# Where transfers stand in SyncE's order: ones rows, token-row values, head blocks, a prefetched chunk and a table of maxima in a five-phase attention and experts kernel

## The chip, the cores and the metric

The kernel runs on one core of a Trainium2 chip. The metric is the device time of the program in microseconds. Before the change three runs gave a median of 3088.19 us (3088.03 to 3088.95). The profiled execution took 3105.57 us, with a span of 3104.0 us.

## The reference

The input x is 4 sequences of 2048 tokens of width 256. It is normalised to xn, and the output is x plus two branches of xn plus routed experts:

```
x  = L0_attn_x                      # [4, 2048, 256]
xn = layernorm(x)
out = x + attn(xn) + ffn(xn)
# attn: per token, softmax over 16 x 16 head-head scores (Q, K roped, heads of 16)
#       score = einsum('bsid,bsjd->bsij', Q, K) / 4;  out = softmax(score) @ V
# ffn:  y = xn + causal attention(rmsnorm(xn)) over the sequence, 16 heads of 16, @ Wo
#       y + moe(rmsnorm(y)): top 2 of 8 experts, hidden width 512, silu
```

So there are two kinds of attention. The sequence attention is causal and runs over 2048 keys for each of 4 x 16 heads. The head-head attention works inside each token, between its 16 heads; the kernel calls its pieces "head blocks" (64 blocks of 128 tokens).

## The kernel before

The program has five phases, each a block of five engine programs with a barrier between blocks. Work on an engine runs in the written order, and so do the transfers issued by one engine's queue.

**Phase 1, project** (0 to 430 us): 16 chunks of 512 tokens (4 sequences, that is batches, of 4 chunks). TensorE makes queries, keys and values; VectorE, ScalarE and GpSimd split queries and keys in three bf16 parts; SyncE stores all results to DRAM. `load_part` (line 78) loads one of 26 parts of a unit: 24 of query and key rows, 2 of values. During batch 1 SyncE loads unit 0, during batches 2 and 3 unit 1 (`load_beside`). Values lie in DRAM per group of 4 heads, `v_padded[b, g, token, 128]`, so a chunk is stored by four transfers with 512-byte rows (line 369). Each keys tile also needs rows of ones, which meet the rows of negated maxima in the queries tile; `set_ones` (line 101) sends them, for both units together 8 transfers, at the end of phase 1 (line 343).

**Phase 2, attend** (430 to 2019 us): 16 units, each 4 heads of one sequence. A unit has 40 steps (query chunk c of 512, key tile kt of 128; lines 725 on). In a step TensorE scores two halves (`scores(n, s, i, u)`, u = 0, 1), ScalarE takes the exponentials (line 1071), and TensorE multiplies the probabilities of two steps before with the values (`values`, line 1152). The softmax needs row maxima beforehand: while unit n is attended, the maxima of unit n+1 are found. TensorE writes score pieces in a ring of three PSUM banks (line 158), 72 pairs of pieces per unit, and VectorE reduces each piece (line 1013, 144 reductions per unit). How many pairs go in each step is set by `ISSUED`, from shares of estimated cost; in a step half of them stand after the second `scores` and half after `values`. At about step 34 the maxima of the next unit are complete. VectorE splits the negated maxima in two bf16 rows and SyncE stores them in the queries tile (`store_neg_rows`, line 97). The first scores of unit n+1 wait for that (`pe.wait_ge(neg_stored, 64 * (n + 1))`).

SyncE's program in a unit is a loop over i, which loads parts of unit n+2 for i under 13, waiting for step 2i of the unit before each pair of parts. For i of 13 and up it waits for no step. Other transfers are put in at fixed i: attention results `store_o` (line 839) for chunks 0, 1, 2 at i = 3, 7, 13; `store_values` (line 130: the quotients of unit n-2, 512 KB) at i = 14; `load_values` (lines 124 and 125: 8 transfers of unit n-1, behind a wait for the landing of the store before) at i = 15; `store_neg_rows(n + 1)` after the loop.

GpSimd meanwhile does half of the head blocks, two per unit: `score_heads` (lines 921 to 929), `shift_heads` (line 935, behind VectorE's `head_maxima`, line 1040, which VectorE has in front of steps 12 and 14), `weigh_heads` (lines 942 to 961, behind ScalarE's exponentials in front of steps 14 and 16). It issues their transfers itself: a store (line 964) and a load (line 910) after each block. It also multiplies raw sums by inverses (`divide`, line 975). The order in unit n is: shift 2n, shift 2n+1, weigh 2n, weigh 2n+1, score 2n+2, score 2n+3, divide n-1.

**Phase 3, route** (2019 to 2280 us): output projection, residual, top-2 routing for 16 chunks, and scatter of the rows by expert (line 1404). It begins with loads of the weights and of the chunks (line 1312), and with the inverse, product and store for the last unit of phase 2. GpSimd has `divide` of that unit (line 1394) in front of everything else, and SyncE has a chain of waits for it in front of the first `store_res`. **Phase 4, experts** and **phase 5, combine** fill the rest.

## Time and profile before

| what | value |
| --- | --- |
| median of 3 runs | 3088.19 us |
| profiled execution / its span | 3105.57 us / 3104.0 us |
| TensorE busy | 2541.4 us (82%) |
| VectorE busy | 2341.3 us (75%) |
| GpSimd busy | 2252.2 us (73%) |
| ScalarE busy | 1544.4 us (50%) |
| phase 1 / 2 / 3 / 4 / 5 | 430 / 1589 / 261 / 632 / 192 us |

The shares of an engine are means over phases with different limits, so they say little of what an edit in one phase is worth. The phases are found by their lines in the timeline. In the rows below PE is TensorE, PEld its weight loads, DVE VectorE, ACT ScalarE, POOL GpSimd, SP SyncE, and a "q" behind the name is the engine's queue of DMA issues. A timeline row gives the start, the length, the engine, the line and the tiles; in brackets stands how long the engine had been idle and which instruction ended that.

### The profile page before, as it was taken

The page shows a single profiled execution, that of the slowest core. Times are in us where ns is not written, and L with a number is a line of the kernel's source. Part 1 is how long each engine was busy: PE and PEld are TensorE (multiplying, and loading weights), DVE is VectorE, ACT ScalarE, POOL GpSimd, SP SyncE. Part 2 cuts the span into 40 slices and gives each one's busy share as a digit, 9 for nine tenths or more (in the row PEclk, how much of TensorE's full clock was granted, in tenths as well). Part 3 has the DMA queues.
Part 4 walks back from the last instruction along what each step waited for, and adds up shares of the span by engine and source line. Part 5 has one row for each costly group of instructions (what it writes and reads, how often), then busy time and mean ns, then how long its engine had stood idle before and what let it go on. Part 6 is the DMA issues. An engine that isn't in the chain of part 4 may idle for free. (4 is left out here: it accounts for less than half of the span.)

```text
span 3104.0 us, 60116 instructions
## 1 busy us (share of the span) xinstructions
PE 2541.4 (82%) x21392; PEld 1305.4 (42%) x21392; DVE 2341.3 (75%) x3764; ACT 1544.4 (50%) x2314; POOL 2252.2 (73%) x1218
## 2 busy tenths in 40 slices
PE   7998968999999999999999999757759888889400
PEld 4544433333333333333333332146647777777400
DVE  4567759888898888988889885035549999999243
ACT  2322236767776767776777777612224444444100
POOL 5443349898989899999989899837736666666476
PEclk9999989999999999999999999967679999999755
DMA  6886542323233232322233211167567666666675
GB/s 191 275 260 210 168 143 56 84 52 83 81 87 76 61 84 78 87 69 70 82 85 86 57 57 42 37 218 244 187 216 213 205 205 204 206 208 211 214 235 187
DMA packets 346973, 435.67 MB, mean 140 GB/s; under 512 B 40858, under 2 KB 276860, under 8 KB 346748
## 3 DMA queue, kind: packets, MB, share of 16 engines
q1 hardware_dynamic: 300796, 350.81, 38.3%
q0 software_dynamic: 17920, 54.55, 5.3%
q10 hardware_dynamic: 28032, 27.27, 2.5%
q8 instruction: 147, 2.41, 0.3%
q14 instruction: 78, 0.64, 0.1%
HBM read 273.43 MB, written 158.47 MB: 139 GB/s over the span
## 5 line engine op out<-in xcount | busy, mean ns | idle before, releaser
L1013 DVE TENSOR_REDUCE p_piece_max<-p_ring 128x1 f32<-128x512 f32 (+3 forms) x2160 | 1281.7, 653 | 186.5 <-PE p_ring L158 97.5
L1071 ACT ACTIVATE p_probs<-p_st 128x1024 f32<-128x1024 f32 (+3 forms) x1280 | 1076.7, 894 | 451.5 <-PE p_st L1134 238.7
L1134 PE MATMUL p_st<-unit_q,unit_k 64*128 64x512 bf16 (+3 forms) x3520 | 417.4, 348 | 27.0 <-SPq L865 17.3
L1152 PE MATMUL p_pv<-p_probs,unit_vg 128*32 128x512 f32 (+3 forms) x3520 | 412.1, 545 | 0.0
L1759 POOL TENSOR_TENSOR p_pv<-p_pr,p_qkv 128x4096 f32<-128x4096 f32 x32 | 347.8, 10868 | 36.3 <-ACT p_pr L1857 35.6
L942 POOL TENSOR_TENSOR p_terms<-p_head_p,p_head_in 128x4096 f32<-128x4096 f32 x32 | 347.8, 10868 | 0.3
L158 PE MATMUL p_ring<-unit_k,unit_q 64*128 64x512 bf16 (+3 forms) x1600 | 272.9, 354 | 69.0 <-DVE p_piece_max L1013 68.6
L1930 PE MATMUL p_y_ps<-p_w,p_hid 128*128 128x256 f32 x1152 | 276.4, 395 | 30.0 <-ACT p_hid L1870 30.0
L921 POOL TENSOR_TENSOR p_terms<-p_head_in 128x4096 f32<-128x4096 f32 x32 | 283.0, 8844 | 7.0 <-POOL p_head_s L929 4.4
L948 POOL TENSOR_TENSOR p_terms<-p_terms 128x2048 f32<-128x2048 f32 (+2 forms) x96 | 252.6, 2631 | 17.1 <-POOL p_terms L948 11.4
L926 POOL TENSOR_TENSOR p_terms<-p_terms 128x2048 f32<-128x2048 f32 (+2 forms) x96 | 252.2, 2627 | 17.2 <-POOL p_terms L926 11.5
L1917 PE MATMUL p_hid_ps<-p_rT,p_w 128*128 128x256 f32 x1152 | 262.1, 381 | 2.2 <-issue 1.8
L1930 PEld LDWEIGHTS p_y_ps<-p_w,p_hid 128*128 128x128 f32 x1152 | 222.2, 198 | 67.0 <-ACT p_hid L1870 37.0
L158 PEld LDWEIGHTS p_ring<-unit_k,unit_q 64*128 64x128 bf16 x1600 | 71.9, 93 | 402.9 <-DVE p_piece_max L1013 388.6
L1917 PEld LDWEIGHTS p_hid_ps<-p_rT,p_w 128*128 128x128 f32 x1152 | 219.5, 191 | 33.5 <-issue 3.4
L1134 PEld LDWEIGHTS p_st<-unit_q,unit_k 64*128 64x128 bf16 x3520 | 142.1, 95 | 207.5 <-ACT p_probs L1071 105.8
L1989 POOL DMA_INDIRECT p_ye<-expert_rows,p_pos x128 | 133.7, 1045 | 79.4 <-issue 78.8
L1152 PE MATMUL p_pv<-p_probs,p_vg 128*32 128x512 f32 (+3 forms) x1600 | 188.0, 547 | 0.0
L1134 PE MATMUL p_st<-p_q,p_k 34*128 34x512 bf16 (+7 forms) x1600 | 187.8, 347 | 0.1
L1404 POOL DMA_INDIRECT sorted_rows<-p_th,p_pos x128 | 130.2, 1017 | 50.4 <-issue 35.7
L1767 POOL DMA_DIRECT2D attn_rows<-p_oh x32 | 18.6, 582 | 198.3 <-DVE p_oh L1820 194.1
L158 PE MATMUL p_ring<-p_k,p_q 64*128 64x512 bf16 (+3 forms) x800 | 135.8, 352 | 32.1 <-DVE p_piece_max L1013 32.0
(188 smaller groups left out, 3678.8 us busy)
## 6 DMA issues: line engine op xcount, KB each, us to landing
p_w<-ffn_w SPq DMA_DIRECT2D x144, 512.0 KB, 5.3
qk_parts<-p_parts SPq DMA_DIRECT2D x64, 384.0 KB, 3.5
head_qkv<-p_heads SPq DMA_DIRECT2D x16, 1536.0 KB, 6.4
p_rows<-sorted_rows SPq DMA_DIRECT2D x72, 256.0 KB, 4.1
expert_rows<-p_y ACTq DMA_DIRECT2D x72, 256.0 KB, 5.6
unit_q<-qk_parts SPq DMA_DIRECT2D x132, 128.0 KB, 3.2
unit_k<-qk_parts SPq DMA_DIRECT2D x132, 128.0 KB, 3.7
p_x<-attn_x SPq DMA_DIRECT2D x32, 512.0 KB, 5.4
```

The lines of the kernel that those rows point to most:

```text
L158: last[half] = nc.tensor.matmul(banks[half][:, k * width:(k + 1) * width], q6[rows, h + k, i * P:(i + 1) * P], k6[rows, h + k, pc * CT:pc ...
L921: step(nc.gpsimd.tensor_tensor(terms[:, :, :, :], head_in[:, u, 0, :, :].unsqueeze(2).to_broadcast([P, H, H, DH]), head_in[:, u, 1, :, :]. ...
L926: step(nc.gpsimd.tensor_tensor(terms[:, :, :, 0:width], terms[:, :, :, 0:width], terms[:, :, :, width:2 * width], ALU.add), before + 2 + k)
L942: step(nc.gpsimd.tensor_tensor(terms[:, :, :, :], head_p[:, u, :, :].unsqueeze(2).to_broadcast([P, H, DH, H]), head_in[:, u, 2, :, :].rear ...
L948: step(nc.gpsimd.tensor_tensor(terms[:, :, :, 0:width], terms[:, :, :, 0:width], terms[:, :, :, width:2 * width], ALU.add), before + 2 + k)
L1013: nc.vector.tensor_reduce(piece_max[:, n % 2, h:h + heads, i, pc], ring_ps[g % RING][:, 0:heads * width].rearrange("p (h k) -> p h k", h=h ...
L1071: nc.scalar.activation(probs[:, 2 * turn_of(s, i) + u, :, 0:width], st_ps[u][:, :, 0:width], ACT.Exp).then_inc(probs_done, 1)
L1134: last = nc.tensor.matmul(st_ps[u][:, half, 0:width], k6[s][rows, PAIR * second + u, kt * P:(kt + 1) * P], q6[s][rows, PAIR * second + u, ...
L1152: last = nc.tensor.matmul(pv_ps[hh * VW:(hh + 1) * VW, skip:CT], vg[s][:, kt, hh * VW:(hh + 1) * VW], probs[:, 2 * turn_of(s, i) + hh % PA ...
L1759: nc.gpsimd.tensor_tensor(pv[:, u, :, :, :], pr[:, u, :, :].unsqueeze(2).to_broadcast([P, H, DH, H]), qkv[:, u, 2, :].rearrange("p (j d) - ...
L1917: last = nc.tensor.matmul(hid_ps[i][:, f * ROW_TILE:(f + 1) * ROW_TILE], w1[:, u, k, (2 * i + f) * P:(2 * i + f + 1) * P], rT[:, k, :], st ...
L1930: last = nc.tensor.matmul(y_ps[t][:, 0:D], hid[:, f, t * P:(t + 1) * P], w2[:, u, f, :], start=f == 0, stop=f == FB - 1)
```

## The change

What the edits do, in program order:

- **Ones rows**: the 8 transfers of `set_ones` for units 0 and 1 move from the end of phase 1 to the front of its second chunk. The loads of unit 1 end two spots earlier.
- **Values as token rows**: a chunk's values are stored by one transfer with 2 KB rows. `load_part` reads 512-byte pieces from them, 2 KB apart.
- **Head blocks by SyncE**: the stores and loads of head blocks go from GpSimd's program to SyncE's, at i = 7 and i = 14 of its loop over a unit; the store waits for the block of that same unit.
- **Table of maxima**: three counts per step (after the first `scores`, after the second, after `values`) take the place of the shares of estimated cost.
- **First chunk of routing**: three loads and the output weights are issued at the end of phase 2, in tiles that both phases keep. Phase 3 loads chunks 1 and 2 before the sums of the last unit. The waits for stores at the end of phase 2 go into phase 3. GpSimd takes the root of chunks 0 and 1 ahead of `divide`, and VectorE takes the reciprocal after these chunks.
- The identity of phase 1 is kept, so phases 3 and 4 don't make their own.

```diff
+def rows_of(v_units):
+    return v_units.rearrange("u t v -> (u t v)").rearrange("(b t x) -> b t x", b=B, t=S)
...
-                for g in range(NG):
-                    sp.dma_start(v_dram[b, g, c * CT:(c + 1) * CT, :].rearrange("(t p) v -> p t v", p=P),
-                                 vx[:, s, :, g * HG:(g + 1) * HG, :].rearrange("p t h v -> p t (h v)")
-                                 ).then_inc(vx_stored[s], 16)
+                sp.dma_start(v_rows[b, c * CT:(c + 1) * CT, :].rearrange("(t p) x -> p t x", p=P),
+                             vx[:, s, :, :, :].rearrange("p t h v -> p t (h v)")).then_inc(vx_stored[s], 16)
             for b in range(B):
                 for c in range(NC):
+                    if b == 0 and c == 1:
+                        wait_apart(sp, consts, 7, apart)
+                        for _, k6_u, _ in units:
+                            set_ones(sp, k6_u, ones, next_loaded)
...
+    FIRST_UNIT = """
+        101 001 011 101 010 011 011 011 111 011 011 110 100 110 100 111 011 111 111 011
+        011 111 011 011 110 101 011 111 011 101 111 011 111 011 001 011 011 011 011 001"""
+    OTHER_UNITS = """
+        100 100 010 101 011 010 011 011 011 111 011 010 011 010 010 111 011 011 011 011
+        011 011 011 011 010 101 011 011 011 011 011 011 011 011 011 011 011 010 101 001"""
...
+        HEADS_STORED_AT = (7, 14)
...
+            def load_heads(m, u):
+                wait_apart(sp, head_done, m + 1, apart)
+                sp.dma_start(head_in[:, u, :, :, :].rearrange("p i h d -> p (i h d)"), head_qkv[m]).then_inc(head_loaded[u], 16)
+
+            def store_heads(m, u):
+                wait_apart(sp, head_done, 2 + m + 1, apart)
+                sp.dma_start(attn_rows[m], head_o[:, u, :, :].rearrange("p h d -> p (h d)")).then_inc(head_stored[u], 16)
...
                     if n and i == 2:
                         load_sums(n - 1)
+                    if i in HEADS_STORED_AT:
+                        u = HEADS_STORED_AT.index(i)
+                        store_heads(2 * n + u, u)
+                        if n + 1 < UNITS:
+                            load_heads(2 * n + 2 + u, u)
                     for c in range(NC - 1):
                         if i == (LAST[c] + LAG + 2) // 2:
                             store_o(n, c)
...
+            sp.dma_start(wo[:, :, :], w["ffn_Wo"].rearrange("(k p) n -> p k n", p=P)).then_inc(wo_loaded, 16)
+            sp.dma_start(first_oT[:, :, :], o_v[0, 0]).then_inc(first_loaded, 16)
+            sp.dma_start(first_xn[:, :, :], xn_v[0, 0]).then_inc(first_loaded, 16)
+            sp.dma_start(first_x[:, :, :], x_v[0, 0]).then_inc(first_loaded, 16)
             store_o(UNITS - 1, NC - 1)
             store_values(UNITS - 2)
-            for slot in range(2):
-                wait_apart(sp, o_stored[slot], N_STORE_O * (1 + NC // 2 * UNITS), apart)
-            wait_apart(sp, quotient_steps, QUOTIENT_STORED * (UNITS - 1), apart)
...
+                    ends = [min(TOTAL, done + sum(spots_of(n)[i][:k + 1])) for k in range(3)]
                     scores(n, s, i, 0)
+                    maxima(done, ends[0])
                     scores(n, s, i, 1)
-                    done, upto = before_step(n, i), ISSUED[n][i]
-                    cut = done + (upto - done + 1) // 2
-                    maxima(done, cut)
+                    maxima(ends[0], ends[1])
                     if i >= LAG:
                         values(n, s, i - LAG)
-                    maxima(cut, upto)
+                    maxima(ends[1], ends[2])
...
+            load(0, 1)
...
+            load(0, 2)
+            for slot in range(2):
+                wait_apart(sp, o_stored[slot], N_STORE_O * (1 + NC // 2 * UNITS), apart)
+            gather_sums(sp, sums, sums_of, UNITS - 1, last_inverse)
+            load(0, 3)
...
+            inverse_rms(0)
+            inverse_rms(1)
             wait_apart(pool, last_quotient, RAW_LANDED, apart)
             nc.gpsimd.tensor_tensor(raw[:, :], raw[:, :], spread[:, :], ALU.mult).then_inc(last_quotient, 1)
-            inverse_rms(0)
-            inverse_rms(1)
```

## Rows read from the trace of the kernel before

**Rows 1.** Busy time in three stretches (us, engines, granted clock, DMA share, GB/s):

```profile
0.00:430.00 430.00, 368.92 (x1313) 189.93 (x1313) 265.12 (x537) 110.29 (x273) 174.81 (x227) 0.97 0.70 220
430.00:2019.00 1589.00, 1459.21 (x16623) 509.17 (x16623) 1308.97 (x2252) 1116.40 (x1376) 1421.20 (x627) 0.99 0.26 71
2019.00:2280.00 261.00, 155.72 (x864) 131.55 (x864) 129.52 (x575) 46.53 (x176) 155.52 (x171) 0.69 0.67 218
```

**Rows 2.** Timeline of SyncE's queue, end of phase 1 (start us, length us, instruction):

```profile
412.02 5.49 SPq L106 DMA_DIRECT2D unit_k<-ones  x8
417.63 0.38 SPq L317 DMA_DIRECT2D qk_parts<-p_parts  x1
...
421.38 4.44 SPq L369 DMA_DIRECT2D v_padded<-p_vx  x4
```

**Rows 3.** Groups of instructions, 640 to 1920 us (busy, mean ns, idle before):

```profile
L1013 DVE TENSOR_REDUCE p_piece_max<-p_ring 128x1 f32<-128x512 f32 (+3 forms) x1854 | 1100.8, 654 | 145.3 <-PE p_ring L158 86.3 <-PE p_ring L145 51.4
```

**Rows 4.** Timeline of TensorE: first scores of units 0, 6 and 7:

```profile
430.27 1.04 PE L1134 MATMUL p_st<-unit_q,unit_k 64*128 64x512 bf16 x4 [17.34 <-SPq L865]
...
1037.04 0.61 PE L1134 MATMUL p_st<-unit_q,unit_k 64*128 64x512 bf16 x4
...
1135.05 0.61 PE L1134 MATMUL p_st<-unit_q,unit_k 64*128 64x512 bf16 x4
```

**Rows 5.** Timeline of GpSimd, unit 5 and start of unit 6:

```profile
971.15 0.62 POOL L935 TENSOR_TENSOR p_head_s<-p_head_s,p_head_max 128x256 f32<-128x256 f32 x1 [2.85 <-DVE p_head_max L1040]
...
998.58 0.63 POOL L964 DMA_DIRECT2D attn_rows<-p_head_o  x1 [0.77 <-POOL p_head_o L961]
...
999.78 10.85 POOL L942 TENSOR_TENSOR p_terms<-p_head_p,p_head_in 128x4096 f32<-128x4096 f32 x1
...
1025.18 0.62 POOL L961 TENSOR_TENSOR p_head_o<-p_head_o,p_head_inv 128x256 f32<-128x256 f32 x1 [0.18 <-POOL p_head_o L960]
...
1070.72 0.62 POOL L935 TENSOR_TENSOR p_head_s<-p_head_s,p_head_max 128x256 f32<-128x256 f32 x1 [3.25 <-DVE p_head_max L1040]
```

**Rows 6.** Timeline of SyncE's queue, second half of unit 6:

```profile
1099.18 2.28 SPq L839 DMA_DIRECT2D o_with_sums<-p_pv_sb  x4
1101.58 0.60 SPq L130 DMA_DIRECT2D o_heads<-p_raw  x1
1111.51 0.31 SPq L124 DMA_DIRECT2D p_raw<-o_with_sums  x1
...
1115.55 0.54 SPq L125 DMA_DIRECT2D p_spread<-o_inverse_sums  x1
1125.46 0.54 SPq L97 DMA_DIRECT2D unit_q<-p_neg_hi  x1
...
1127.31 0.61 SPq L97 DMA_DIRECT2D unit_q<-p_neg_lo  x1
```

**Rows 7.** DMA issues (KB, median us to landing); last row: line 130, o_heads<-p_raw:

```profile
unit_q<-p_neg_lo SPq DMA_DIRECT2D x22, 8.0 KB, 2.4
...
DMA to landing us min/median/max: 2.6/9.7/10.1
```

**Rows 8.** Busy time in short stretches around two stalls, columns as Rows 1:

```profile
675.40:678.80 3.40, 3.40 (x24) 0.92 (x24) 1.94 (x4) 0.20 (x1) 3.40 (x1) 0.58 0.02 5
...
1952.00:1958.80 6.80, 4.61 (x24) 0.79 (x24) 0.00 (x0) 4.54 (x7) 6.75 (x4) 0.54 0.04 13
```

**Rows 9.** Timeline of ScalarE in unit 15:

```profile
1952.81 0.42 ACT L1078 ACTIVATE p_head_p<-p_head_s 128x256 f32<-128x256 f32 x1 [4.57 <-POOL p_head_s L935]
```

**Rows 10.** Timeline, start of phase 3:

```profile
2018.90 1.70 SPq L113 DMA_DIRECT2D p_sums<-o_with_sums  x4
...
2051.86 2.34 POOL L1394 TENSOR_TENSOR p_raw<-p_raw,p_spread 128x1024 f32<-128x1024 f32 x1 [31.16 <-DMA p_spread<-o_inverse_sums]
...
2057.09 0.40 SPq L1333 DMA_DIRECT2D res<-p_res  x1
...
2074.96 1.33 POOL L1404 DMA_INDIRECT sorted_rows<-p_th,p_pos  x1 [0.18 <-issue]
```

More of the change, by code:

```diff
@@ L726, in phase2_attend, with spots_of @@
     LAG = 2
[L728 removed]
     TOTAL = N_PAIR * (UNITS - 1)
[L730 to L745 removed]
+    FIRST_UNIT = """
[4 more added lines that the diff above has]
+        011 011 011 011 010 101 011 011 011 011 011 011 011 011 011 011 011 010 101 001"""
+    SPOTS = [[[int(k) for k in step] for step in unit.split()] for unit in (FIRST_UNIT, OTHER_UNITS)]
+    assert all(len(unit) == N_STEP for unit in SPOTS)
+    def spots_of(n):
+        return SPOTS[1 if n else 0]
+    ISSUED = [[0] * N_STEP for _ in range(UNITS)]
+    count = 0
+    for n in range(UNITS):
+        for i in range(N_STEP):
+            count = ISSUED[n][i] = min(TOTAL, count + sum(spots_of(n)[i]))
+    assert all(ISSUED[n][N_STEP - 7] >= N_PAIR * (n + 1) for n in range(UNITS - 1))
     NEGATED_AT = [min(N_PAIR * u + 1, TOTAL) for u in range(1, UNITS)]
@@ L750, in before_step @@
         return ISSUED[n][i - 1] if i else ISSUED[n - 1][N_STEP - 1] if n else 0
-    with SHARED["until_attended"], ExitStack() as ctx:
+    x_v, xn_v, w = SHARED["chunks"]
+    o_v = o.rearrange("(b k g) d (c t) -> b c (g d) k t", b=B, k=KD, c=NC)
+    v_rows = rows_of(v_units)
+    with ExitStack() as ctx:
         sb = lambda name, shape, dt=F32: ctx.enter_context(nc.sbuf_tensor(name, shape, dt))
         sem = lambda name: ctx.enter_context(nc.semaphore(name))
+        keep_sem = lambda name: SHARED["stack"].enter_context(nc.semaphore(name))
+        keep = lambda name, shape: SHARED["stack"].enter_context(nc.sbuf_tensor(name, shape, F32, side="right"))
+        first_x, first_xn = keep("first_x", [P, TT, D]), keep("first_xn", [P, TT, D])
+        first_oT, wo = keep("first_oT", [P, KD, CT]), keep("wo", [P, KD, D])
+        SHARED["first"] = (first_x, first_xn, first_oT, wo)
         ident, ident_b, mask_q, mask_k, ones = SHARED["consts"]
@@ L865, in _ @@
             sp.sem_inc(neg_stored, 64)
+            for u in range(2):
+                load_heads(u, u)
             set_ones(sp, k6[2], ones, ones_set)
@@ L995, in _ @@
             divide(UNITS - 2)
-            for u in range(2):
-                wait_apart(pool, head_stored[u], 16 * UNITS, apart)
         @block.vector
@@ L1330, in _ @@
             wait_apart(sp, last_quotient, QUOTIENT_STORED, apart)
+            wait_apart(sp, quotients_before, QUOTIENT_STORED * (UNITS - 1), apart)
+            for u in range(2):
+                wait_apart(sp, head_stored[u], 16 * UNITS, apart)
             def store_res(b, c):
@@ L1415, in _ @@
             dve.wait_ge(chain, 1)
-            dve.wait_ge(last_inverse, SUMS_LANDED)
-            nc.vector.reciprocal(inverse[:, :], sums[:, :]).then_inc(last_inverse, 1)
             dve.wait_ge(small_loaded, 32)
@@ L1451, in _ @@
                 scale_rms(0, c, c)
+            dve.wait_ge(last_inverse, SUMS_LANDED)
+            nc.vector.reciprocal(inverse[:, :], sums[:, :]).then_inc(last_inverse, 1)
             def body(b, c, n, ahead):
```

113 lines of the change are left out of this document (40 added, 73 removed).

## The prediction, made before the changed kernel ran

> **What bounds the kernel now.** I read the busy time by stretch first. Phase 2 is half of the span; there TensorE is busy 1459 of 1589 us, GpSimd 1421, VectorE 1309, and the DMA share is only 0.26 [rows 1]. So three engines are near their limit and bandwidth is free: phase 2 is a matter of order. In phase 1 and 3 the DMA share is 0.70 and 0.67.
>
> Next the groups between 640 and 1920 us, 13 units. VectorE's maxima take 1100.8 us and have 145.3 us of idle time in front, all ended by TensorE [rows 3]: 11.2 us per unit in which no piece is ready. That is the most that a better placing of pieces can give. A unit lasts 1135.05 - 1037.04 = 98.0 us from first scores to first scores [rows 4].
>
> Then GpSimd's timeline. From one `shift` of the odd block to the next are 99.6 us, of which 3.25 are a wait for VectorE's head maximum [rows 5]: GpSimd's own round is 96.3 us, so it is right behind. Its product of the even block ends at 998.58 - 0.77 = 997.81, and the next block begins at 999.78: 1.97 us for a store, a load and the wait ahead of them, twice per unit. Last SyncE's queue in the second half of a unit: result store at 1099.18, quotient store 1101.58, eight loads 1111.51 to 1116.09, negated maxima 1125.46 to 1127.92 [rows 6]. The next unit starts at 1135.05, so that chain has about 5 us to spare today (landing 2.4 us, [rows 7]). This slack is what I watch.
>
> **Ones rows and values, phase 1.** At the end SyncE spends 5.49 us on eight ones transfers ahead of the last parts store, and 4.44 us on four values stores, the last thing in the phase [rows 2]. The first go, of the second three quarters go: 5.5 + 3.3 = -8.8 us, as what follows (landing, barrier, first scores at 430.27) keeps its length [rows 2, 4]. The ones are issued in the second chunk instead, 5.5 us of SyncE's time; each chunk gives back 3.3 us by the single store, and TensorE is the busy engine of the phase (368.9 of 430 us [rows 1]), so I take 0 there, at most +5.5. The shorter issues may help where SyncE is late: 0 to -5. The reads of values stay 512-byte pieces, hidden in phase 2's DMA share: 0, not over 0.5 us a unit. Range of the part -14 to -3.
>
> **Table.** 72 pairs per unit as before, 82 in the first. In whole-width steps both put one pair after the second scores and one after `values`; it is the narrow diagonal steps that change. Four groups of them stand in a unit, so of the 11.2 us about 2.8 belong to each. In steps 10 and 11, and again in 22 and 23, the old count is 1 and then 0, and the new one 2, 1 and 2, 2: these two groups no longer run dry, which would be 5.6 us; the other two hardly change. I take 5; bounds 0 and 11.2, and 1 lost should the new places be worse. Alone that would make a unit about 93 us.
>
> **Head blocks.** GpSimd loses 2 x 1.97 = 3.9 us a unit: its round falls to 92.4 us and would permit those 93. But the transfers are now in SyncE's order, and there is the step that I think decides. At i = 14 SyncE waits for the odd block *of the same unit*. Behind that wait stand, in order: its store, a load, the quotient store, a wait for that to land, eight loads of raw sums, and only then the negated maxima of the next unit, for which the first scores wait.
>
> When is the odd block done? VectorE has its maximum in front of step 14; the old table and the new one both have 23 pairs before that step, so I keep the old time: 1070.72 - 1037.04 = 33.7 us after the unit's first scores [rows 4, 5]. From that `shift` to the end of the odd block are 1025.80 - 971.15 = 54.65 us, now less 1.97 [rows 5]. Sum 86.4 us. It can't be hidden: GpSimd needs this time whatever the others do. (The wait at i = 7, for the even block, ends some 26 us earlier and delays only loads for two units ahead and a result store that is not needed before the unit's end: 0.)
>
> From there, each from its row:
> - store and load of head blocks, 0.63 + 0.55 and 0.15 of waking: 1.3, to 87.7 us
> - quotient store to landing: 2.6 to 9.7 us [rows 7]. The 9.7 is the median behind a result store issued directly ahead [rows 6]; that one is now 20 us earlier, and 0.5 MB of head blocks stand in front instead. I take 4.5, nearer to the undisturbed row: 92.2
> - eight loads: 1116.09 - 1111.51 = 4.6 [rows 6]: 96.8
> - four stores of negated maxima, last issued 1.9 us after the first, 2.4 us landing [rows 6, 7]: 101.2
>
> At the low end (2.6) it is 99.3, at the high end (9.7) 106.4. All are above the 98.0 of now. TensorE would run dry near 93 us and stand 8 us. The trace has a shorter stall: ScalarE, and TensorE behind it, waited 4.57 us for GpSimd in unit 15, and in the 6.8 us after 1952.0 the granted clock was 0.54, the level of 1.2 GHz, where it had been at 2.4 [rows 8, 9]. A dip of 3.4 us as at 675.4 also leaves TensorE fully busy at 0.58 [rows 8], so about half its length is lost, 1.7 us; I add 1.8: a unit of 103.0 us.
>
> The Trainium skill's page "TensorE: Matmul & The Clock Gate", section "HAM oscillation — how this bites in real kernels", says the same of a recurring wait: each one re-throttles the array and its cost is paid each time, not once. Without that term units would be 101.2 us and the prediction 3098.
>
> The chain holds for the starts of units 3 to 15: 13 x (103.0 - 98.0) = +65 us. Unit 2's start has no quotient store before it: 87.7 + 4.6 + 1.9 + 2.4 = 96.6, -1.4 us. Unit 0 to 1 has neither, and gets the table's gain, -4 (0 to -8). In unit 15 no maxima are left; GpSimd arrives with time in hand, which takes away the 4.57 us wait [rows 9], but the last product now waits for SyncE's quotient chain behind the last block: 0, between -5 and +5. The barrier that no longer waits for stores is in this.
>
> **First chunk of routing.** Phase 3 starts at 2018.90; GpSimd sits 31.16 us for the last unit's sums and multiplies at 2051.86, then come the first residual store at 2057.09 and the first scatter at 2074.96, 56.1 us after the start [rows 10]. After the change chunks 0 and 1 are ready by then. The chain through sums, inverse and product stays about 33 us long (its gather is later, its other loads earlier), plus 2.3 of product, and GpSimd has it still in front of the first scatter: scatter 0 at some 37 us. Chunk 2 needs the first residual store, which stands behind the chain, so the second scatter gains a little less. I take -18 us, between -24 and -8; identities and weights are in it.
>
> **Sum.** -8.8 - 4 - 1.4 + 65 + 0 - 18 = +32.8 us. The profiled execution's 3105.6 becomes 3138.4. The runs' median lies 17.4 us below the profiled execution, and I carry that over: 3121 us.
>
> **Rivals.**
> - *Chain at its floor.* The quotient lands in 2.6 us and the clock stays up: units of 99.3, 13 x 1.3 = +17, sum -15: 3073. The row of the undisturbed store speaks for it [rows 7], the half megabyte ahead of it against. Up to units of 101 it reaches 3095.
> - *SyncE's chain is not last; the table pays.* The other side: if the odd block were done early enough, units are held by GpSimd's round of 92.4 us or by the table at 93: 14 x -5 = -70, with -8.8 and -18: about 2991, up to 3040 for half the gain. For it speaks only that the ends of the old unit had slack [rows 6]; against it the 86.4 us, which has no free term. It decides from a block done before 78 us on.
> - *Quotient lands as late as now.* 9.7 us: units of 106.4 + 1.8, 13 x 10.2 = +133, sum +101: 3189. For it speaks that 13 of 16 such stores took about that [rows 7]; against it that all of these stood behind a result store. The skill's page "DMA: Bandwidth & Descriptors", section "Queues, rings and completion order", says that each DMA engine takes its ring in order and that a semaphore's increment lands only after earlier writes of that engine; by that the 9.7 us belong to the store ahead, and the landing goes down when it is gone.
> - *Phase 3 gives nothing*, since its DMA share of 0.67 [rows 1] hides it: +18 on any of these.
>
> **Chances.** Forecast (units 101.5 to 105.5, 3095 to 3150) 0.52; floor 0.18; table pays 0.13; late landing 0.17. 0.2% (6 us) is what a measurement of this kernel can tell from no change. Faster takes the table case and half of the floor: 0.23; same 0.07; slower 0.70. The range 3070 to 3172 leaves out the table case and part of the late landing; the likeliest case by itself has 3095 to 3150.
>
> **What would show it.** In the trace after: first scores of units 3 to 15 released by SyncE's stores of negated maxima, 101 to 105 us apart, VectorE and TensorE both idle before them; SyncE waiting for GpSimd's line 961 at the two head stores; the quotient store's landing at 3 to 6 us; granted clock low at each unit's start; first scatter some 37 us after phase 3 begins; phase 1 ending near 421 us. Units of 93 us, or first scores released by something else, make the prediction wrong.

## The result and the profile after

The changed kernel takes 3123.11 us (median of 4 runs, 3122.17 to 3123.83) against 3088.11 us before on the same chip (3083.71 to 3088.95): a ratio of 1.0116, 95% interval 1.0099 to 1.0134, that is 35 us slower. 3121 was forecast. The profiled execution took 3122.17 us, with a span of 3120.5 us.

Busy time by stretch of the kernel after, the stretches that answer to [rows 1] (us, busy TensorE, weight loads, VectorE, ScalarE, GpSimd; granted clock, DMA share, GB/s):

```profile
0.00:422.50 422.50, 366.01 (x1315) 188.83 (x1317) 264.82 (x537) 110.42 (x273) 175.07 (x228) 0.99 0.68 224
422.50:2061.20 1638.70, 1494.90 (x16623) 512.90 (x16622) 1322.62 (x2252) 1117.27 (x1376) 1381.56 (x563) 0.96 0.30 69
2061.20:2312.00 250.80, 158.31 (x868) 133.03 (x868) 132.18 (x576) 48.22 (x180) 158.27 (x169) 0.69 0.71 231
```

Against [rows 1], phases 1 and 3 are shorter, and phase 2 is 50 us longer with the same instructions of TensorE and VectorE, and its granted clock went from 0.99 to 0.96. GpSimd has less to do and is still not faster through its units. The waits of the same kernel between 430 and 2040 us say what it waits for (us in total, times, longest us):

```profile
PEld p_st L1159 <- DMA unit_q<-p_neg_lo: 42.7, 9, 5.6
PE p_st L1159 <- DMA unit_q<-p_neg_lo: 40.3, 9, 5.3
PEld p_st L1159 <- DMA p_q<-p_neg_lo: 17.5, 5, 4.5
PE p_st L1159 <- DMA p_q<-p_neg_lo: 16.3, 4, 4.3
```

Line 1159 is `scores`. The weight loads wait at 14 unit starts (9 of the one tile name and 5 of the other), all of them for SyncE's stores of negated maxima: units 2 to 15. At unit 2 it is only 0.2 us; TensorE's matmuls stand at the other 13, for 3.4 to 5.3 us each. In the kernel before, TensorE never waits for them.

The chain for one start, in SyncE's queue of the kernel after (start us, length us):

```profile
1130.44 0.37 SPq L891 DMA_DIRECT2D attn_rows<-p_head_o  x1
1130.92 0.36 SPq L887 DMA_DIRECT2D p_head_in<-head_qkv  x1
1131.39 0.37 SPq L136 DMA_DIRECT2D o_heads<-p_raw  x1
1135.82 0.32 SPq L130 DMA_DIRECT2D p_raw<-o_with_sums  x1
...
1140.66 0.54 SPq L131 DMA_DIRECT2D p_spread<-o_inverse_sums  x1
1141.34 0.54 SPq L103 DMA_DIRECT2D unit_q<-p_neg_hi  x1
...
1143.19 0.59 SPq L103 DMA_DIRECT2D unit_q<-p_neg_lo  x1
```

GpSimd, with which the chain begins, and TensorE, with which it ends (the same kernel's timeline; in brackets the idle time and what ended it; two starts of units are shown, 102.0 us apart):

```profile
1043.07 1.03 PE L1159 MATMUL p_st<-unit_q,unit_k 64*128 64x512 bf16 x4 [4.46 <-DMA unit_q<-p_neg_lo]
1077.66 0.62 POOL L969 TENSOR_TENSOR p_head_s<-p_head_s,p_head_max 128x256 f32<-128x256 f32 x1 [3.75 <-DVE p_head_max L1065]
1129.73 0.62 POOL L995 TENSOR_TENSOR p_head_o<-p_head_o,p_head_inv 128x256 f32<-128x256 f32 x1 [0.18 <-POOL p_head_o L994]
1145.07 1.03 PE L1159 MATMUL p_st<-unit_q,unit_k 64*128 64x512 bf16 x4 [4.32 <-DMA unit_q<-p_neg_lo]
```

Read them as one line: the odd block is done at 1130.35, its store goes out 0.1 us later, the quotient store at 1131.39; SyncE stands until that has landed, 4.43 us; then eight loads that no one needs for the next unit, then the four stores that TensorE stands for. [rows 6] show the same transfers with the quotient store 24 us earlier in the unit.

**Where the 35 us are.** The profile of before that the prediction had was of a slower execution: a second profile of the same kernel (run c0 below) has a span of 3086.5 us. Measured from that one, the difference of the spans is 34.0 us. Cut at the first exponentials of the units and at the start of phase 3, it falls apart so:

| stretch | before | after | difference | predicted |
| --- | --- | --- | --- | --- |
| start to first exponentials | 430.1 | 423.6 | -6.5 | -8.8 |
| unit 0 | 111.9 | 115.5 | +3.6 | -4 |
| unit 1 | 98.0 | 96.2 | -1.8 | -1.4 |
| units 2 to 14, mean | 98.16 | 102.35 | 13 x 4.19 = +54.5 | 13 x 5.0 = +65 |
| unit 15 to start of phase 3 | 98.7 | 95.1 | -3.5 | 0 |
| phase 3, to the first expert matmul | 263.9 | 252.3 | -11.6 | -18 |
| rest | 807.9 | 807.2 | -0.7 | 0 |
| sum | | | +34.0 | +32.8 |

### The profile page after: what moved, and what is told of

Same layout as the page of the kernel before. It is cut to its first block and busy times, and to the rows that moved or that the text cites. A ratio compares the mean times of both kernels' runs of the same rounds, so it can differ in the third digit from the quotient of the medians.

```text
span 3120.5 us, 59986 instructions
## 1 busy us (share of the span) xinstructions
PE 2578.9 (83%) x21392; PEld 1308.7 (42%) x21392; DVE 2352.7 (75%) x3764; ACT 1545.3 (50%) x2314; POOL 2214.2 (71%) x1150
## 5 line engine op out<-in xcount | busy, mean ns | idle before, releaser
L1159 PE MATMUL p_st<-unit_q,unit_k 64*128 64x512 bf16 (+3 forms) x3520 | 448.9, 359 | 74.6 <-DMA unit_q<-p_neg_lo 40.3
L1778 POOL TENSOR_TENSOR p_pv<-p_pr,p_qkv 128x4096 f32<-128x4096 f32 x32 | 347.5, 10861 | 42.9 <-ACT p_pr L1876 42.2
L1159 PE MATMUL p_st<-p_q,p_k 34*128 34x512 bf16 (+7 forms) x1600 | 200.5, 355 | 22.8 <-DMA p_q<-p_neg_lo 16.3
L1814 DVE TENSOR_TENSOR p_prod<-p_q_ps,p_qkv 128x4096 f32<-128x4096 f32 x32 | 141.5, 4421 | 32.0 <-ACT p_q_ps L1869 31.9
L1430 POOL DMA_INDIRECT sorted_rows<-p_th,p_pos x128 | 134.6, 1051 | 37.5 <-issue 36.6
```

Of the source, the lines that this page charges most:

```text
L1159: last = nc.tensor.matmul(st_ps[u][:, half, 0:width], k6[s][rows, PAIR * second + u, kt * P:(kt + 1) * P], q6[s][rows, PAIR * second + u, ...
L1778: nc.gpsimd.tensor_tensor(pv[:, u, :, :, :], pr[:, u, :, :].unsqueeze(2).to_broadcast([P, H, DH, H]), qkv[:, u, 2, :].rearrange("p (j d) - ...
```

## The experiments

**Theory.** SyncE's wait for the odd head block at i = 14 holds up the negated maxima of the next unit behind it, in a chain of head transfers, quotient landing, eight loads and four stores; that is all of the loss, and it hides what the table gives. **Rivals.** The new table itself makes units longer; SyncE's queue is simply too full in any order; the loss comes from somewhere in the whole of the edits and can't be put on one.

**a1: the same transfers, later in the queue.** The even block's move goes to i = 13, behind the result store, the odd one's behind `store_neg_rows`:

```diff
-                    if i in HEADS_STORED_AT:
-                        u = HEADS_STORED_AT.index(i)
-                        store_heads(2 * n + u, u)
-                        if n + 1 < UNITS:
-                            load_heads(2 * n + 2 + u, u)
...
+                    if i == 13:
+                        move_heads(n, 0)
...
                 if n + 1 < UNITS:
                     store_neg_rows(n + 1, (s + 1) % SLOTS)
+                move_heads(n, 1)
```

> The changed kernel, but SyncE stores and loads the even head block after the result store of i = 13, and the odd one after the negated maxima of the next unit. SyncE's-order theory: the 102.35 us units lose their stall and the half-clock steps behind it; what is left is the table, whose unit 1 shows VectorE 2 us less idle than before (11.0 for 13.1 us), so units of about 96 us, 13 x 6.3 = 82 us less, median about 3041. Rival one (the new table or the merged values make the units long): units stay over 100 us, median over 3110. Rival two (head transfers by SyncE cost by themselves, wherever they stand): units 98 to 100, median 3065 to 3095.

Measured: 3034.83 us (3033.15 to 3038.67), ratio to before 0.9833 (0.9817 to 0.9850). Of the units 2 to 14, twelve take 96.2 us and the last 96.6. SyncE's queue in this kernel:

```profile
1082.82 0.68 SPq L891 DMA_DIRECT2D attn_rows<-p_head_o  x1
1083.61 0.36 SPq L887 DMA_DIRECT2D p_head_in<-head_qkv  x1
1084.09 0.51 SPq L136 DMA_DIRECT2D o_heads<-p_raw  x1
1093.15 0.32 SPq L130 DMA_DIRECT2D p_raw<-o_with_sums  x1
...
1097.19 0.54 SPq L131 DMA_DIRECT2D p_spread<-o_inverse_sums  x1
1105.45 0.54 SPq L103 DMA_DIRECT2D unit_q<-p_neg_hi  x1
...
1107.30 0.59 SPq L103 DMA_DIRECT2D unit_q<-p_neg_lo  x1
1108.01 0.50 SPq L891 DMA_DIRECT2D attn_rows<-p_head_o  x1
```

The quotient now takes 9.1 us to land, twice as long as in the changed kernel, and it costs nothing: between the last load, 1097.19, and the maxima, 1105.45, SyncE waits for VectorE, not for a transfer. The negated maxima go out, and only then does the queue turn to the odd block, which had been done since 1104.6. First scores follow at 1114.89, 7.6 us after the last store, and TensorE waits for nothing there. The same transfers in the same queue: only their order was wrong. 88 us lie between the two orders. Of these, 13 x 6.1 = 79 are in the units and 8 in the end of unit 15 (95.1 to 87.2 us), where the last quotient's chain had stood behind the last block. The even block's call moved too; a2, which leaves it at i = 7, has units of 96.8 us against 96.2, so its place can have cost 0.6 us a unit at most.

**a2: only the quotient store taken out from behind the wait.** The heads' places stay; `store_values` goes ahead of them at i = 14:

```diff
+                    if n > 1 and i == 14:
+                        store_values(n - 2)
                     if i in HEADS_STORED_AT:
...
-                    if n > 1 and i == 14:
-                        store_values(n - 2)
```

> The changed kernel with one thing moved: at i = 14 the quotient store of unit n-2 is issued ahead of the wait for the odd head block, so it has landed when the eight loads come. SyncE's-order theory: the chain loses 1 us of issue and the 2.7 to 4.5 us of landing, and is then as that of unit 1 to 2, which took 96.2 us; units of 96.5 to 98, median 3050 to 3068. Rival (the stall hangs on something else than the sum of this chain, such as GpSimd being late): units stay at 101 to 103, median 3115 to 3125.

Measured: 3047.61 us, ratio 0.9872 (0.9856 to 0.9889); units of 96.79 us. The wait for the odd block is still there, at the same place of the queue, and what is gone is the landing behind it and the store's issue. The block is done 85.4 us after the first exponentials, the last store of maxima follows 8.1 us later and the next exponentials 3.3 us after that, 96.8 us in all. The chain is now just at the edge: of the units 2 to 14 some take 96.2 us as in a1 and some up to 99.2, and TensorE's weight loads still wait for these stores, but for 1.5 us at most. So a wait of SyncE is harmless up to the moment when its chain passes the unit's other work. It came out just under the 3050 to 3068 that I had expected.

**a3: head transfers by GpSimd again**, as before, all else changed:

```diff
+                wait_apart(pool, head_done, 2 + m + 1, apart)
+                pool.dma_start(attn_rows[bass.ds(m, 1), :, :].rearrange("a p d -> p (a d)"),
+                               head_o[:, u, :, :].rearrange("p h d -> p (h d)")).then_inc(head_stored[u], 16)
...
-                    if i in HEADS_STORED_AT:
```

> The changed kernel with the transfers of head blocks issued by GpSimd, as before the change. SyncE's-order theory: no stall; GpSimd's round is 96.3 us again, so units of 96.3 to 97, median about 3045. If the SyncE transfers are not the cause: median over 3110. Against a1 it tells what GpSimd's 3.9 us per unit are worth: nothing if the table can't go below 96, 3 us a unit if it can.

Measured: 3045.24 us, 0.9859 (0.9843 to 0.9876); units of 96.37 us, as against 96.24 with SyncE in the good order. The 3.9 us that GpSimd saves in a unit are worth 0.1 us there: it waits for VectorE's head maximum instead, 3.75 us before a `shift` in the stretch of a1 that I read. Over 13 units that is 1.7 of the 10 us between a3 and a1. The largest part is the end of unit 15, 96.6 against 87.2 us, where GpSimd is the last one to arrive; unit 0 is 2.4 us longer, and phase 3 is 4.8 us shorter (why, the account of the prediction says). The two profiles differ by 15.1 us, 5.4 of them behind phase 3, where the code is the same.

**a4: a1 with the old shares in place of the table.**

```diff
-    SPOTS = [[[int(k) for k in step] for step in unit.split()] for unit in (FIRST_UNIT, OTHER_UNITS)]
...
+    def spots_of(n):
+        def split(i):
+            k = ISSUED[n][i] - before_step(n, i)
+            return [0, (k + 1) // 2, k // 2]
```

> As a1 (head transfers late in SyncE's order), but with the old placing of the maxima. It prices the table without the stall. From VectorE's idle time in unit 1 I expect the old table to cost 2 us a unit: units of 98.0, median about 3068. Rival (the table was worth the 5 us of the prediction and the stall hid it): a1 at 93 to 94 us a unit, 4 to 5 us under this one.

Measured: 3063.2 us, 0.9920 (0.9903 to 0.9937); units of 98.47 us. The group of maxima between 640 and 1920 us, in a4:

```profile
L1047 DVE TENSOR_REDUCE p_piece_max<-p_ring 128x1 f32<-128x512 f32 (+3 forms) x1845 | 1096.0, 655 | 143.4 <-PE p_ring L164 83.9 <-PE p_ring L151 52.3
```

and in a1:

```profile
L1041 DVE TENSOR_REDUCE p_piece_max<-p_ring 128x1 f32<-128x512 f32 (+3 forms) x1846 | 1107.0, 656 | 100.7 <-PE p_ring L164 43.7 <-PE p_ring L151 42.9
```

The idle time in front of the maxima falls from 143.4 us, the 145.3 of [rows 3], to 100.7: 3.3 us less per unit, of which 2.2 come out as shorter units. That is the table's worth, less than half of the 5 us that I took.

**e1: the kernel before with only the head transfers given to SyncE**, at i = 7 and 14:

```diff
+                    if i in (7, 14):
+                        u = (7, 14).index(i)
+                        store_heads(2 * n + u, u)
+                        if n + 1 < UNITS:
+                            load_heads(2 * n + 2 + u, u)
```

> The kernel before with the head transfers alone given to SyncE, at the changed kernel's places (i = 7 and 14), the old placing of maxima kept, nothing else changed. Theory: the chain behind the odd block sets the unit whatever the table: units of 102.3 us in place of 98.2, 13 x 4.2 = +55, about 3142. Rival: old table and SyncE's chain don't overlap but add up, or the old table has VectorE's head maximum at another time: units of 104 to 105, 3165 to 3175. Rival two: without the other edits there is slack and units stay near 98 to 99: 3090 to 3100.

Measured: 3167.29 us, 1.0265 (1.0239 to 1.0292): this one edit costs 79 us by itself, and the other edits take 44 back. Units take 104.33 us, not the 102.3 of my theory; the first rival was right. From the first exponentials to the odd `shift` are 35.9 us here (mean of units 2 to 14) against 33.8 in the changed kernel; from there the chain has the same length, 68.4 against 68.5. So the 2 us lie in the time of the head maximum. Where no stall comes before it, the old table has it at 33.0 us (c0) and the new one at 32.5 (a1): 0.5 us is the placing by itself, and the stall adds 2.9 us with the old table and 1.3 with the new. The clock differs in that stretch. The first 12 us after one unit's first scores in e1 (columns as above):

```profile
1051.20:1055.20 4.00, 3.21 (x34) 1.42 (x32) 1.39 (x3) 1.98 (x2) 3.37 (x4) 0.50 0.20 47
1055.20:1059.20 4.00, 3.22 (x34) 1.64 (x32) 3.27 (x6) 1.80 (x3) 4.00 (x1) 0.50 0.00 0
1059.20:1063.20 4.00, 4.00 (x46) 1.66 (x46) 1.78 (x4) 1.59 (x4) 3.82 (x2) 0.50 0.00 0
```

and of the same unit in the changed kernel:

```profile
1043.40:1047.40 4.00, 4.00 (x42) 2.01 (x40) 1.67 (x3) 2.75 (x3) 3.37 (x4) 0.50 0.24 48
1047.40:1051.40 4.00, 3.62 (x58) 1.71 (x54) 2.76 (x5) 2.66 (x5) 4.00 (x1) 0.89 0.00 0
1051.40:1055.40 4.00, 3.92 (x52) 1.38 (x48) 3.91 (x8) 2.65 (x4) 3.90 (x1) 1.00 0.34 75
```

The unit shown is one of the clearer ones; over the 16 us from the first scores of each of the units 3 to 14 the granted clock is 0.81 in the changed kernel, 0.69 in e1 and 1.00 in a1, which has no stall. The stall is not longer in e1, but shorter: 2.9 us on the mean of these starts (1.4 to 4.3) against 4.3 (3.4 to 5.2). In e1 TensorE is idle for 0.8 us in each of the first two pieces as well. That the placing of pairs in the first steps keeps the clock low for longer fits this, but e1 lacks the changed kernel's other edits too, and no run had the table alone beside this stall, so I leave it as likely.

**a6: the odd head block at i = 13**, so the result store of chunk 2 follows it, directly ahead of the quotient store:

```diff
-        HEADS_STORED_AT = (7, 14)
+        HEADS_STORED_AT = (7, 13)
```

> The changed kernel (3123.1 us) with the odd head block's store and load at i = 13 in place of 14, so ahead of the result store of chunk 2, which then stands directly ahead of the quotient store, behind the same wait. Theory: the wait for the odd block (done 86 us into the unit) holds all that follows; the result store adds 2.3 us of issues and the quotient lands some 9.7 us after its issue, as before the change, not 4.4: units of 102.4 + 2.3 + 5.3 = 110, minus nothing for the clock, 13 x 7.6 = +99: about 3220. Rival one: the landing time doesn't depend on the store ahead: +2.3 a unit, 3153. Rival two: the two head stores at i of 13 or 14 are the same place and nothing changes: 3123.

Measured: 3202.2 us, 1.0368 (1.0351 to 1.0386); units of 107.32 us. One number of the place is worth 79 us. Its queue:

```profile
1157.30 0.36 SPq L891 DMA_DIRECT2D attn_rows<-p_head_o  x1
1157.77 0.36 SPq L887 DMA_DIRECT2D p_head_in<-head_qkv  x1
1158.24 2.05 SPq L861 DMA_DIRECT2D o_with_sums<-p_pv_sb  x4
1160.41 0.36 SPq L136 DMA_DIRECT2D o_heads<-p_raw  x1
1168.10 0.31 SPq L130 DMA_DIRECT2D p_raw<-o_with_sums  x1
```

and the landing of all 16 such quotient stores of a6:

```profile
DMA to landing us min/median/max: 2.7/7.6/10.9
```

The result store adds 2.05 us of issues, and the quotient behind it lands after 7.7 us here in place of 4.4. From the odd block's end to the next exponentials are 20.6 us on the mean in place of 15.8: 1.8 of the 4.8 in issues, 3.4 in the landing, the rest, -0.4, in loads and maxima. I had expected 5.3 for the landing; 3220 was 18 us too high. The Trainium skill's page "DMA: Bandwidth & Descriptors", section "Queues, rings and completion order", has each DMA engine take its ring in order; that a store lands later with another one issued right ahead of it agrees, 7.6 against 4.5 us (medians of all 16 stores of either kernel).

**a5: a1 with the old counts for unit 0 alone.**

```diff
-        101 001 011 101 010 011 011 011 111 011 ...
+        011 011 011 000 021 011 021 011 021 011 ...
```

> The kernel with both head transfers late (3034.8 us), with the old counts of pairs per step for unit 0 alone, written as a table; the other units keep the new one. The first unit took 111.9 us before, 115.5 with the change, 114.2 with late head transfers and 111.1 with the old placing everywhere. Theory: the new first-unit table itself costs 3 us, as it puts VectorE's first head maximum behind a different number of pieces; unit 0 then takes 111 and the time is about 3032. Rival: unit 0 is held by the head blocks' late first loads or by what comes out of phase 1, and its length stays at 114, the time at 3035.

Measured: 3033.93 us, 0.9826 (0.9809 to 0.9842). Unit 0 takes 111.4 us in place of 114.2, as expected; in the whole the 2.8 us can't be told from a1's time. In the profiles of all runs unit 0 takes 114.2 to 116.5 us with the new counts and 111.1 to 112.3 with the old, so its cost there is clear.

**b1 and b2: phase 1's edits, each alone on the kernel before.** b1 moves the ones transfers and nothing else:

```diff
+                    if b == 0 and c == 1:
+                        wait_apart(sp, consts, 7, apart)
+                        for _, k6_u, _ in units:
+                            set_ones(sp, k6_u, ones, next_loaded)
```

> The kernel before with the ones transfers alone moved to the front of the second chunk (and unit 1's loads ended two spots earlier). The whole change brought the first exponentials from 430.1 to 431.4 us forward to 423.7. Theory: the 5.5 us of issues at the end of phase 1 go and cost nothing in the second chunk: first exponentials at 425 to 426, all else as before, 3083. Rival: the second chunk pays for them (up to 5.5 us), first exponentials at 430 and 3088.

Measured over 11 runs: 3083.86 us, 0.9982 (0.9973 to 0.9991), 4.7 us faster than before. First exponentials at 423.4 us, 6.7 before c0's 430.1. b2 has the values as token rows:

```diff
-                for g in range(NG):
-                    sp.dma_start(v_dram[b, g, c * CT:(c + 1) * CT, :].rearrange("(t p) v -> p t v", p=P),
...
+                sp.dma_start(v_rows[b, c * CT:(c + 1) * CT, :].rearrange("(t p) x -> p t x", p=P),
```

> The kernel before with values stored as token rows alone, one transfer per chunk. Theory: three of four stores go at the end of phase 1, 3.3 us, and the reads of 512-byte pieces 2 KB apart hide in phase 2: first exponentials at 427 to 428, units of 98.2 us as before, 3085. Rival: the scattered reads delay the parts of the next units, units get longer by 0.5 us or more, 3092 or more.

Measured over 11 runs: 3088.45 us, 0.9996 (0.9987 to 1.0006): no difference that can be told from noise, though the interval (4.0 us faster to 1.9 slower) doesn't exclude the forecast 3.3. First exponentials at 427.8 us, 2.3 before c0's, and units of 98.47 against 98.16 and 98.38 in the two profiles of before. On top of b1 it brings nothing: b1 by itself already reaches the 423.6 us of the whole change. The end of phase 1 says why. b1, SyncE's queue and GpSimd's first instruction of phase 2:

```profile
412.74 0.51 SPq L363 DMA_DIRECT2D head_qkv<-p_heads  x1
413.37 4.46 SPq L366 DMA_DIRECT2D v_padded<-p_vx  x4
422.03 0.53 POOL L899 MEMSET p_piece_max<- 128x512 f32 x1 [12.48 <-POOLq L178]
```

The changed kernel, with one transfer in place of the four:

```profile
412.75 0.51 SPq L371 DMA_DIRECT2D head_qkv<-p_heads  x1
413.37 0.44 SPq L373 DMA_DIRECT2D v_padded<-p_vx  x1
...
422.20 0.53 POOL L936 MEMSET p_piece_max<- 128x512 f32 x1 [12.64 <-POOLq L184]
```

The last store is issued at the same 413.37, its issue ends 4 us earlier, and phase 2 begins at the same time. What the phase waits for is the bytes: they have all landed at 421.45 us in b1 and at 421.60 in the changed kernel. The DMA share from 415 to 420 us is 1.06 in b1 and 1.03 in the changed kernel, and the landing of a values store has gone from 5.6 us (256 KB, c0) to 8.2 (1 MB). Shortening an issue that lies beside a transfer at full rate gains nothing.

**c1: a1, with GpSimd's product and VectorE's reciprocal of the last unit ahead of chunks 0 and 1 again**, while the prefetch stays:

```diff
-            inverse_rms(0)
-            inverse_rms(1)
             wait_apart(pool, last_quotient, RAW_LANDED, apart)
             nc.gpsimd.tensor_tensor(raw[:, :], raw[:, :], spread[:, :], ALU.mult).then_inc(last_quotient, 1)
+            inverse_rms(0)
+            inverse_rms(1)
```

> The kernel with late head transfers (3034.8 us), but in the route phase GpSimd has the last unit's product ahead of the roots of chunks 0 and 1 again, and VectorE the reciprocal ahead of these chunks; the prefetch of the first chunk, the kept weights and SyncE's order stay as changed. Theory: what made the route phase 18.9 us shorter is that the routing of chunk 0 and 1 goes on beside the chain through the last sums: with the product first, 20 us of routing lie behind it again, the first scatter comes some 57 us after the phase begins in place of 43, and the time is 3048 to 3053. Rival: the prefetched loads gave it, the order of the engines does nothing: 3035.

Measured: 3046.42 us, 0.9867 (0.9851 to 0.9883), 11.6 us over a1. GpSimd in c1 (first line: the start of phase 3):

```profile
1973.65 0.31 POOL L1403 MEMSET p_zeros<- 128x256 f32 x1 [3.79 <-POOLq L765]
2003.31 2.34 POOL L1423 TENSOR_TENSOR p_raw<-p_raw,p_spread 128x1024 f32<-128x1024 f32 x1 [28.33 <-DMA p_spread<-o_inverse_sums]
2027.43 1.43 POOL L1433 DMA_INDIRECT sorted_rows<-p_th,p_pos  x1 [0.20 <-issue]
```

The same three in the changed kernel, which answer to [rows 10]:

```profile
2061.04 0.31 POOL L1400 MEMSET p_zeros<- 128x256 f32 x1 [1.49 <-POOLq L765]
...
2099.98 2.34 POOL L1422 TENSOR_TENSOR p_raw<-p_raw,p_spread 128x1024 f32<-128x1024 f32 x1 [11.97 <-DMA p_spread<-o_inverse_sums]
...
2103.99 1.24 POOL L1430 DMA_INDIRECT sorted_rows<-p_th,p_pos  x1 [0.20 <-issue]
```

Without the edit of the order the first scatter is 53.8 us after the phase's start. With it the scatter is at 41.5 in a1, from which c1 differs by this alone, and at 42.9 in the changed kernel; before it was 56.1 (55.9 in c0). So 12.3 of a1's 14.4 us are the routing of chunks 0 and 1 that now lies beside the chain through the last sums, and 2.1 are left for the prefetch and the weights; in the length of the whole phase they are 9.1 and 2.6. But the chain has grown: the product stands at +29.7 us in c1, at +37.5 in a1 and at +38.9 in the changed kernel, where VectorE takes the reciprocal only behind both chunks.

**d1: what the experiments point to.** a5 with the gather of the last sums ahead of chunk 2's loads, and the reciprocal between chunks 0 and 1:

```diff
             for c in range(2):
                 add_attention(0, c, c)
                 add_x(0, c, c)
                 scale_rms(0, c, c)
-            dve.wait_ge(last_inverse, SUMS_LANDED)
-            nc.vector.reciprocal(inverse[:, :], sums[:, :]).then_inc(last_inverse, 1)
+                if c == 0:
+                    dve.wait_ge(last_inverse, SUMS_LANDED)
+                    nc.vector.reciprocal(inverse[:, :], sums[:, :]).then_inc(last_inverse, 1)
```

> The kernel with late head transfers and the old counts for unit 0 (3033.9 us), and in the route phase the gather of the last sums ahead of the loads of chunk 2, and VectorE's reciprocal between chunks 0 and 1 in place of behind both. Theory: the reciprocal was done 27.4 us after the phase began only because it stood behind chunk 1's scaling; now at 18 to 22, the product ends some 6 us earlier and the first scatter comes at 35 to 37 us in place of 41.4: 3028. Rival: the gathered sums land late, VectorE then holds up chunk 1 and the scatters come no earlier: 3034 or a little more.

Measured: 3026.89 us (3025.02 to 3028.77), 0.9796 (0.9781 to 0.9811): 2.0% faster than before, and 3.1% faster than the changed kernel. GpSimd in d1:

```profile
1970.78 0.31 POOL L1403 MEMSET p_zeros<- 128x256 f32 x1 [3.84 <-POOLq L765]
2001.47 2.34 POOL L1425 TENSOR_TENSOR p_raw<-p_raw,p_spread 128x1024 f32<-128x1024 f32 x1 [3.75 <-DMA p_spread<-o_inverse_sums]
2009.22 1.24 POOL L1433 DMA_INDIRECT sorted_rows<-p_th,p_pos  x1 [0.20 <-issue]
```

The product is at +30.7 us in place of a1's +37.5, and the first scatter at +38.4 in place of +41.5: 7 us of the chain gave 3 at the scatter, which I had expected at 35 to 37; GpSimd comes to it 5.4 us after the product, so it is likely that the routing of chunk 0 itself is then the last to arrive. In the profiles 4.9 of the 7.2 us between a5 and d1 are in phase 3, the others in units with the same code. The two edits were not run apart.

**c0: the kernel before, profiled once more.**

> The kernel before, unchanged, profiled a second time. Its first profile was 17 us above the median of its runs, and the last phase (combine) was 8 to 9 us longer in it than in every later profile. If that was a chance of this one execution, the new profile has the combine phase at about 180 us in place of 189 and lies nearer to 3088; if profiling adds it, it is near 3105 again.

Measured: 3088.02 us in the profiled execution, its span 3086.5; the median of the runs beside it is 3087.9. The first profile's span is 17.5 us longer, in three places: 4.2 before phase 3 (1.3 in phase 1, the rest in single units of 99.6 and 100.8 us, of which c0 has fewer), 7.1 in phase 3, among its scatters, and 6.2 behind it, in the last phase. That every profile comes out longer is excluded; it was one slower execution.

## Why the prediction was right, and where its steps were not

**The mechanism and the chain.** The step on which all hung, SyncE's wait at i = 14 holding the negated maxima, is shown: by the releaser at the starts of units 3 to 15, by a1 (the wait moved behind them: all of the stall goes), and by e1 (the wait alone brings it). The chain's terms, as means over units 2 to 14, from the first scores of a unit (which are 1.2 us before its first exponentials):

| point of the chain | predicted | measured |
| --- | --- | --- |
| odd `shift` | 33.7 | 35.0 |
| odd block done | 86.4 | 87.7 |
| quotient store issued | 87.7 | 88.9 |
| it has landed, first load | 92.2 | 93.5 |
| last store of maxima issued | 98.7 | 100.5 |
| next first scores | 101.2, and 1.8 for the clock | 102.35 |

Of my two open prices, the quotient's landing was right (4.5 against a median of 4.4). The clock's cost doesn't come on top of the chain but delays the head maximum inside it. Against the 33.7 us that I had kept from the old kernel the odd `shift` is 1.3 us late, in place of 1.8. In part that is luck: a1, with the same table and no stall, has it at 33.2, so that stall and low clock cost 1.8 us and the table had taken 0.5 off. The last landing took 1.9 us in place of 2.4, and the eight loads and four stores 7.0 in place of 6.5. Together the unit came out 0.65 us shorter than 103.0. The prediction's rule of the Trainium skill (page "TensorE: Matmul & The Clock Gate", section "HAM oscillation — how this bites in real kernels"), that a recurring wait pays for the clock each time, agrees with the trace: at every start of the units 3 to 14 the clock went down to the 1.2 GHz level during the stall of 3.4 to 5.2 us (0.50 over the 3 us from the first scores), and in a1, without the stall, at none.

**Thirteen units: -10.5 us off.** 8.5 of that are the 0.65 us, 13 times. The other 2 are the base: 98.16 us in place of the 98.0 that I read off one unit.

**Table: the size was wrong.** [rows 3] put 137.7 of the 145.3 us of idle time down to TensorE, not all of it. 5 us a unit were taken, by giving each of four groups of narrow steps 2.8 us of the idle time and two of them back. a1 against a4 has 2.2, a1's units are 96.2 and not 93. Nothing of the total hung on it except units 0 and 1, but the rival "the table pays" did: it priced 2991 us, and a1, which is that case made real, takes 3035 (for half the gain the rival's own terms give 3026, not 3040). Its GpSimd half was right in the round (92.4 us and a wait of 3.75 in 96.2) and worth 0.1 us a unit, as a3 shows.

**Unit 0: wrong sign.** I took -4 us from the table, with no look at FIRST_UNIT's own counts. It became 3.6 us longer, and a5 shows 2.8 of it to be those counts. The changed kernel has 115.5 where a1 has 114.2, but so has c1, whose code is a1's there, so this remainder is no more than two executions differ by.

**Phase 1: the ones right, the values wrong.** -5.5 was forecast for the ones and they brought 6.7 by the profiles (b1); -3.3 for the values store, which brought nothing on top. The failed step is "what follows (landing, barrier, first scores) keeps its length": the landing took up what the issue had given.

**Phase 3: right place, too large.** -18 was taken from a first scatter at +37 us. It is at +42.9, and two steps were wrong. One is "the chain stays about 33 us long": its product ends at +41.3 us where I had put +35.3. VectorE's reciprocal is queued behind two chunks, which I didn't count; d1, with the reciprocal one chunk earlier and the gather sooner, has 7 us of it back. The other is "chunks 0 and 1 are ready by then". VectorE's first addition of the phase waits for the gate weights. In the changed kernel SyncE issues the prefetch only 6 to 4 us before the phase begins, behind the last quotient's chain, and these weights land at +14.2. In a3 SyncE had issued the prefetch 21 us before the phase, and they land at +8.4. VectorE's first addition, in the changed kernel (phase 3 from 2061.04) and in a3 (from 1987.42):

```profile
2075.30 1.29 DVE L1452 TENSOR_TENSOR p_x<-p_mla_ps,first_xn 128x512 f32<-128x512 f32 x2 [12.73 <-DMA p_gate_w<-ffn_gate_w]
1995.86 1.29 DVE L1455 TENSOR_TENSOR p_x<-p_mla_ps,first_xn 128x512 f32<-128x512 f32 x2 [6.90 <-DMA p_gate_w<-ffn_gate_w]
```

With the reciprocal behind two chunks just the same, a3 has the product's end at +35.5 and the first scatter at +37.2, as forecast. So each of the two, put right, takes back most of the miss (d1: first scatter at +38.4; a3: +37.2). That the weights land later because the transfers of unit 15 are still under way is likely, but no run had that alone. In the phase as a whole the change is -11.6 us by c0; against the first profile of before it would look like -18.8, and 7.1 of that are that profile's own slow phase 3.

**Unit 15: 0 was forecast, -3.5 came.** The wait of [rows 9] is gone, as forecast. With the quotient chain out of the way the same stretch is 87.2 us (a1): there were 11 us to be had, and the wait gave 8 of them back.

**The sum.** +32.8 against +34.0 in the profiles is closer than the steps deserve: the misses are +2.3 (phase 1), +7.6 (unit 0), -0.4 (unit 1), -10.5 (units 2 to 14), -3.5 (unit 15), +6.4 (phase 3) and -0.7, and they cancel to +1.2. That 3121 came within 2 us of 3123.11 is luck; that the kernel got slower, and by what, is not. The step that decided the sign was sound and gave 54.5 of its 65 us. Carrying over the 17.4 us by which the profile lay above the median was right, as c0 shows.

## What to carry to other kernels

When transfers move to another engine's queue, go through everything that stands behind each new wait, up to the first item that the critical engine needs: here a wait that ends 86 us into the unit, with 16 us of transfers behind it, made units of 96 us last 102. That is more than all the other edits gave, and the same call behind the negated maxima cost nothing. Put a wait for late work behind the urgent stores of its queue. And time saved on an engine or on an issue counts only if nothing beside it is longer: 3.9 us a unit of GpSimd gave 0.1 us, and 4 us of issues at a full DMA share gave none.

## What the runs showed of the hardware that I had not expected

- The landing of the same 512 KB store went with what was issued ahead of it in its queue: 4.4 us behind 0.5 MB of head blocks, 7.6 (up to 10.9) behind a result store as well.
- Four stores of 256 KB, issued from 413.37 us on, and one of 1 MB issued at 413.37 had all landed at the same time, 421.45 and 421.60 us; the DMA share from 415 to 420 us was 1.06 and 1.03.
- The longer stall did not cost more low clock: over the 16 us from the first scores the mean clock was 0.81 in the changed kernel, behind stalls of 4.3 us on the mean, and 0.69 in e1, behind stalls of 2.9.
- One kernel's profiled executions differ by 17.5 us in span (3104.0 and 3086.5), in stretches with the same code; a difference of under 0.5% between two single profiles needs a second one.
